# Transposed tiles of the adjacency matrix kept in HBM and read back in the last two graph layers

**Trace summary.** One profiled execution on the slowest core, in us unless ns is written; L12 is line 12 of the kernel. 1 busy time (PEld: TensorE's weight loads), 2 busy tenths in 40 slices (PEclk: granted clock), 3 DMA queues, 4 the chain that ended last, 5 costly groups with the idle time before them and its releaser, 6 DMA issues.

```text
span 1553.3 us, 24666 instructions
## 1 busy us (share of the span) xinstructions
PE 1364.2 (88%) x8966; PEld 1174.1 (76%) x8966; DVE 1194.8 (77%) x2041; ACT 1025.4 (66%) x1836; POOL 435.8 (28%) x1303
## 2 busy tenths in 40 slices
PE   5368998999849989989998999999999499999990
PEld 3257776888749888888888888888888388888880
DVE  4889995787699999999995667777776456666662
ACT  3467775444559989988995566666666456666661
POOL 0101002000000111011101036666666635555446
PEclk9679999999959999999999999999999899999995
DMA  9999875565344444444445455555555445555520
GB/s 333 395 371 369 309 264 193 199 241 195 128 150 176 163 163 163 163 163 163 163 163 218 163 217 205 188 204 217 217 196 191 156 159 221 218 217 217 219 94 14
DMA packets 77274, 316.81 MB, mean 204 GB/s; under 512 B 3296, under 2 KB 12640, under 8 KB 73056
## 3 DMA queue, kind: packets, MB, share of 16 engines
q1 hardware_dynamic: 76432, 315.11, 54.5%
q10 hardware_dynamic: 720, 0.13, 0.0%
HBM read 313.13 MB, written 2.10 MB: 203 GB/s over the span
## 4 chain that ended last, share of the span: by engine, by line
PE 44%; DVE 29%; POOL 16%; issue 4%; DMA 3%; SPq 2%; ACT 2%; POOLq 0%; ACTq 0%
PE TP L461 9%; PE TP L562 7%; PE OT L482 5%; DVE ring L1240 5%; PE OT L483 5%; PE OT L484 5%; DVE ring L1230 5%; DVE R L1236 4%; POOL ps L1358 4%; PE OT L585 4%; PE OT L587 3%; PE OT L586 3%; DMA ring<-in_adj_dram 3%; POOL spare L1296 2%; DVE e_beside L1240 2%
## 5 line engine op out<-in xcount | busy, mean ns | idle before, releaser
L1050 DVE TENSOR_TENSOR lo<-TP,hi 128x512 fp32r<-128x512 f32 x512 | 349.3, 688 | 184.9 <-ACT hi L741 181.7
L741 ACT ACTIVATE hi<-TP 128x512 fp32r<-128x512 f32 x512 | 301.9, 596 | 214.2 <-PE TP L461 213.7
L623 PE MATMUL OT<-H,ET 128*128 128x128 f32 x2048 | 288.7, 285 | 38.9 <-ACT ET L870 37.8
L461 PEld LDWEIGHTS TP<-idf,ring 128*128 128x128 f32 x2048 | 255.6, 140 | 67.8 <-issue 0.2
L461 PE MATMUL TP<-idf,ring 128*128 128x128 f32 x2048 | 306.5, 272 | 0.0
L623 PEld LDWEIGHTS OT<-H,ET 128*128 128x128 f32 x2048 | 255.4, 196 | 62.3 <-ACT ET L870 58.4
L702 ACT ACTIVATE hi<-TP 128x512 fp32r<-128x512 f32 x256 | 151.6, 598 | 145.8 <-PE TP L562 140.1
L1006 DVE TENSOR_TENSOR lo<-TP,hi 128x512 fp32r<-128x512 f32 x256 | 172.4, 686 | 63.9 <-ACT hi L702 60.6
L562 PEld LDWEIGHTS TP<-idf,ring 128*128 128x128 f32 x1024 | 132.8, 146 | 59.4 <-DMA ring<-in_adj_dram 17.3
L562 PE MATMUL TP<-idf,ring 128*128 128x128 f32 x1024 | 158.8, 280 | 21.3 <-DMA ring<-in_adj_dram 21.2
L870 ACT ACTIVATE ET<-TP 128x512 f32<-128x512 f32 x256 | 143.2, 624 | 14.1 <-PE TP L608 14.0
(11 more groups left out here) (187 smaller groups left out, 2541.6 us busy)
## 6 DMA issues: line engine op xcount, KB each, us to landing
ring<-in_adj_dram SPq DMA_DIRECT2D x144, 2048.0 KB, 8.6
ring<-in_adj_dram SPq DMA_DIRECT2D x4, 1024.0 KB, 5.5
H<-in_L_gnn_inlayer_dram SPq DMA_DIRECT2D x2, 1024.0 KB, 8.1
e_beside<-in_L_gnn_inlayer_dram SPq DMA_DIRECT2D x2, 1024.0 KB, 13.3
out_dram<-X SPq DMA_DIRECT2D x8, 256.0 KB, 6.9
W<-in_L_gnn_W_dram ACTq DMA_DIRECT2D x1, 128.0 KB, 3.8
W<-in_L_gnn_W_dram SPq DMA_DIRECT2D x1, 64.0 KB, 12.4
W<-in_L_gnn_weight_dram SPq DMA_DIRECT2D x1, 64.0 KB, 11.6
```

The costliest lines, as they stand in the source:

```text
L461: mm = pe.transpose(TP[j % BUFS][:, r * P:(r + 1) * P], quarter[c][:, r, (j % QT) * P:(j % QT + 1) * P], idf[:, :])
L623: mm = pe.matmul(OT[i // R4][:, r * P:(r + 1) * P], ET[:, g % BUFS, k, :], H[:, g * R4 + k, :], start=(g == 0 and k == 0), stop=(g == GROU ...
L741: act.activation(hi[:, j % BUFS, :], TP[j % BUFS][:, :], ACT.Copy).then_inc(hi_done, 1)
L1050: dve.tensor_tensor(lo[:, j % BUFS, :], TP[j % BUFS][:, :], hi[:, j % BUFS, :].bitcast(F32), ALU.subtract).then_inc(lo_done, 1)
```

**Timings so far.**

| | before |
|---|---|
| time, median of 3 | 1557.74 us (1557.49 to 1558.85) |
| the profiled execution | 1555.12 us, span 1553.3 us |
| TensorE busy | 1364.2 us (88%) |
| VectorE busy | 1194.8 us (77%) |
| ScalarE busy | 1025.4 us (66%) |
| GpSimd busy | 435.8 us (28%) |
| HBM read / written | 313.13 MB / 2.10 MB |

**Task.**

```python
def _L0_gnn_ref(X, adj, W, b):            # layer 0
    adj_hat = adj + jnp.eye(adj.shape[0], dtype=adj.dtype)
    d_inv_sqrt = 1.0 / jnp.sqrt(jnp.sum(adj_hat, axis=1))
    adj_norm = adj_hat * d_inv_sqrt[:, None] * d_inv_sqrt[None, :]
    return relu(adj_norm @ (X @ W) + b)
...
    # layer 1: coefs = softmax(leaky_relu(adj * (f1[:, None] + f2[None, :])) + bias_mat); vals = coefs @ inlayer
...
def _L2_gnn_ref(x, adj, weight):          # layer 2
    support = d_inv_sqrt[:, None] * adj_hat * d_inv_sqrt[None, :]
    return relu((support @ x) @ weight)
...
def _L3_gnn_ref(x, adj, embed, layer, embed_bias, layer_bias):
    h = h_add(h_mul(x, embed), embed_bias[None, :])
    neigh = exp_map_zero(adj @ log_map_zero(h))
    return h_add(h_mul(concatenate((x, neigh), axis=1), layer), layer_bias[None, :])
```

**Change tried.**

- In layer 0's upper part each turned tile is written back over its place in the ring: every third by GpSimd as hi + lo, the others by ScalarE as a copy of TP. Each finished quarter is stored to a scratch tensor in HBM before its slot is loaded again.
- The pass of layer 2 transposes only the 112 tiles below the diagonal; ScalarE copies these back too, and they are stored. The other tiles are loaded already turned, and ScalarE and VectorE read them from the ring in place of TP.
- The pass of layer 3 loads all tiles turned and has no transposes. Its first two blocks do quarters 0 to 2 first and the fourth quarter of both after that.
- Both passes are unrolled; the steps at which the block work stands are moved (LATE2 from 49 to 54, MOBIUS2 from 33 to 35, W3 from 22 to 25 and others).
- GpSimd's 128 x 1 filler operations are left out, its results signal directly; VectorE's copies through xw and stage are left out.

```diff
+SEQ = ([(1, s, c) for s in range(BLOCKS) for c in range(QUARTERS)]
+       + [(2, s, c) for s in range(2) for c in range(QUARTERS - 1)] + [(2, s, QUARTERS - 1) for s in range(2)]
+       + [(2, s, c) for s in range(2, BLOCKS) for c in range(QUARTERS)])
+def natural_columns(p, s, c):
+    return min(max(R4 * s - QT * c, 0), QT) if p == 1 else 0
+WORK = [(p, s, QT * c + i, q, i < natural_columns(p, s, c)) for q, (p, s, c) in enumerate(SEQ) for i in range(QT)]
...
+            def store0(n):
+                b, c = UNITS0[n]
+                first = max(b * ROWS - c * QCOLS, 0)
+                m = unit_end[n] - RUN_START[BELOW]
+                sp.wait_ge(at_kept, m - POOL_BEFORE[m])
+                sp.wait_ge(at_added, POOL_BEFORE[m])
+                sp.dma_start(at_d[b, c, :, :, first:QCOLS], quarter[n % QUARTERS][:, :, first:QCOLS])\
+                  .then_inc(at_stored[n % QUARTERS], 16)
...
-                    sp.wait_ge(turned, unit_end[n - QUARTERS])
+                    store0(n - QUARTERS)
+                    sp.wait_ge(at_stored[slot], 16 * (n // QUARTERS))
...
+            def slot_free(q):
+                p, s, c = SEQ[q]
+                low = natural_columns(p, s, c)
+                if low:
+                    sp.wait_ge(at_kept, ACT_ABOVE + NATURAL_BEFORE[q * QT + low])
+                    sp.dma_start(at_d[s, c, :, :, 0:low * P], quarter[q % QUARTERS][:, :, 0:low * P])\
+                      .then_inc(at_stored[q % QUARTERS], 16)
+                    sp.wait_ge(at_stored[q % QUARTERS], 16 * STORED_AFTER[q])
+                if low < QT:
+                    sp.wait_ge(lo_done, STEPS + (q + 1) * QT)
...
+                m = k - BUFS - RUN_START[BELOW]
+                if m >= 0 and not on_pool(m):
+                    pe.wait_ge(at_kept, m - POOL_BEFORE[m] + 1)
...
+            def gcn_passes():
+                for n in range(len(WORK) + POST_STEPS):
+                    if n < len(WORK) and WORK[n][4]:
+                        turn(n)
+                    if 0 <= n - LAG < len(WORK):
+                        product(n - LAG)
...
+            def keep_at0(k):
+                if on_pool(k - RUN_START[BELOW]):
+                    return
+                act.wait_ge(lo_done, k + 1)
+                act.activation(unit_of0(k), TP[k % BUFS][:, :].rearrange("p (r m) -> p r m", r=R4), ACT.Copy).then_inc(at_kept, 1)
...
+            def keep_at(n):
+                act.wait_ge(lo_done, STEPS + n + 1)
+                act.activation(unit_of(n), TP[NATURAL_BEFORE[n] % BUFS][:, :].rearrange("p (r m) -> p r m", r=R4),
+                               ACT.Copy).then_inc(at_kept, 1)
...
+                if on_pool(m):
+                    pool.wait_ge(lo_done, k + 1)
+                    pool.tensor_tensor(unit_of0(k), hi[:, k % BUFS, :].bitcast(F32).rearrange("p (r m) -> p r m", r=R4),
+                                       lo[:, k % BUFS, :].bitcast(F32).rearrange("p (r m) -> p r m", r=R4), ALU.add)\
+                        .then_inc(at_added, 1)
```

More of the change, by code:

```diff
@@ L65 @@
     POST0.append(max(RUN_START[BELOW + _o + 1] - RUN_START[BELOW] + LAG + 4, POST0[-1] + POST0_STEPS if POST0 else 0))
+ABOVE = STEPS - RUN_START[BELOW]
+SEQ = ([(1, s, c) for s in range(BLOCKS) for c in range(QUARTERS)]
[4 more added lines that the diff above has]
+WORK = [(p, s, QT * c + i, q, i < natural_columns(p, s, c)) for q, (p, s, c) in enumerate(SEQ) for i in range(QT)]
+NATURAL_BEFORE = list(itertools.accumulate((int(u[4]) for u in WORK), initial=0))
+LAST_OF = {(p, s): n for n, (p, s, _, _, _) in enumerate(WORK)}
+BASE = []
+for _g in range(2 * BLOCKS):
+    BASE.append(LAST_OF[(_g // BLOCKS + 1, _g % BLOCKS)] + 1)
+    if _g > BLOCKS:
+        BASE[_g] = max(BASE[_g], BASE[_g - 1] + 28)
+POST_STEPS = 2 * TILES
 GROUPS = TILES // R4
@@ L103, in build @@
         hT = yw[:, :, :].rearrange("p r n -> p (r n)")
-        stage_hi = sb("stage_hi", [P, R4, F], F32R)
-        stage_lo = sb("stage_lo", [P, R4, F], F32R)
+        sb("room", [P, 3, R4, F])
         oT = [sb(f"oT{e}", [P, ROWS]) for e in range(2)]
@@ L227, in build @@
         turned = sem("turned")
+        at_kept = sem("at_kept")
+        at_added = sem("at_added")
+        at_stored = [sem(f"at_stored{i}") for i in range(4)]
         hi_done = sem("hi_done")
@@ L274, in build @@
         stored = sem("stored")
+        at_d = nc.dram_tensor("at_scratch", (BLOCKS, QUARTERS, P, R4, QCOLS), F32, kind="Internal").ap()
         block = ctx.enter_context(nc.Block())
         ROWTILE_USES = BLOCKS + L0_USES
-        QUARTER_USES = [None,
-                        [ROWTILE_USES + TILES // 2] * 2 + [ROWTILE_USES] * 2,
-                        [ROWTILE_USES + BLOCKS + TILES // 2] * 2 + [ROWTILE_USES + BLOCKS] * 2]
+        uses = [ROWTILE_USES + TILES // 2] * 2 + [ROWTILE_USES] * 2
+        IN_AFTER = []
+        for q, (p, s, c) in enumerate(SEQ):
+            uses[q % QUARTERS] += 2 if 0 < natural_columns(p, s, c) < QT else 1
+            IN_AFTER.append(uses[q % QUARTERS])
+        uses = [L0_USES] * QUARTERS
+        STORED_AFTER = []
+        for q, (p, s, c) in enumerate(SEQ):
+            uses[q % QUARTERS] += 1 if natural_columns(p, s, c) else 0
+            STORED_AFTER.append(uses[q % QUARTERS])
         SUMS_DMAS, CONST_DMAS = 5, 8
-        PER2 = 63
-        PER3 = 47
+        PER2 = 58
+        PER3 = 42
         def tiles_of(t, s):
@@ L328, in column_blocks_below, with unit_of0, on_pool @@
             return min(max(R4 * s - QT * c, 0), QT)
+        def unit_of0(k):
+            b, j = next((b, j1 + k - RUN_START[r]) for r, (b, j1, _) in enumerate(RUNS) if k < RUN_START[r + 1])
+            return quarter[UNITS0.index((b, j // QT)) % QUARTERS][:, :, j % QT * P:(j % QT + 1) * P]
+        def on_pool(m):
+            return m % 3 == 1
+        POOL_BEFORE = list(itertools.accumulate((int(on_pool(m)) for m in range(ABOVE)), initial=0))
+        ACT_ABOVE = ABOVE - POOL_BEFORE[-1]
         def settle(carrier, s, value):
@@ L349, in load @@
                              .rearrange("(r p) m -> p r m", p=P)).then_inc(adj_in[c], 16)
[L351 to L360, removed]
             def quarter_used(s, c):
@@ L401, in _ @@
             for e in range(2):
-                sp.wait_ge(turned, unit_end[len(UNITS0) - QUARTERS + e])
+                store0(len(UNITS0) - QUARTERS + e)
+                sp.wait_ge(at_stored[e], 16 * L0_USES)
                 sp.dma_start(ring[:, e, :], adj_d[e * P:(e + 1) * P, :]).then_inc(adj_in[e], 16)
+            for e in range(2, QUARTERS):
+                store0(len(UNITS0) - QUARTERS + e)
             for u in range(1, TILES // 2):
@@ L414, in after_layer1 @@
                     sp.wait_ge(et_turned, ESTEPS - GROUPS * (4 - c))
-            load_pass(STEPS, after_layer1)
-            load_pass(2 * STEPS, lambda c: sp.wait_ge(turned, 2 * STEPS - TILES + QT * (c + 1)))
+            def slot_free(q):
[8 more added lines that the diff above has]
+                    sp.wait_ge(lo_done, STEPS + (q + 1) * QT)
+            for q, (p, s, c) in enumerate(SEQ):
+                if q < QUARTERS:
+                    after_layer1(q)
+                else:
+                    slot_free(q - QUARTERS)
+                low = natural_columns(p, s, c)
+                if low:
+                    sp.dma_start(quarter[q % QUARTERS][:, :, 0:low * P],
+                                 adj_d[s * ROWS:(s + 1) * ROWS, c * QCOLS:c * QCOLS + low * P]
+                                 .rearrange("(r p) m -> p r m", p=P)).then_inc(adj_in[q % QUARTERS], 16)
+                if low < QT:
+                    sp.dma_start(quarter[q % QUARTERS][:, :, low * P:QCOLS], at_d[s, c, :, :, low * P:QCOLS])\
+                      .then_inc(adj_in[q % QUARTERS], 16)
             out_v = out_d.rearrange("(t p) f -> p t f", p=P)
@@ L454, in _, with turn, product @@
                 mm.then_inc(f_done, 1)
[L456 to L459, removed]
+            def turn(n):
+                _, _, j, q, _ = WORK[n]
+                i, m = j % QT, NATURAL_BEFORE[n]
+                if i == 0:
+                    pe.wait_ge(adj_in[q % QUARTERS], 16 * IN_AFTER[q])
+                if m >= BUFS:
+                    pe.wait_ge(at_kept, ACT_ABOVE + m - BUFS + 1)
                 for r in range(R4):
-                    mm = pe.transpose(TP[j % BUFS][:, r * P:(r + 1) * P],
-                                      quarter[c][:, r, (j % QT) * P:(j % QT + 1) * P], idf[:, :])
+                    mm = pe.transpose(TP[m % BUFS][:, r * P:(r + 1) * P],
+                                      quarter[q % QUARTERS][:, r, i * P:(i + 1) * P], idf[:, :])
                 mm.then_inc(turned, 1)
-            def product(p, s, e, j, first_block):
+            def product(n):
+                p, s, j, _, _ = WORK[n]
+                e = s % 2
                 y_hi, y_lo = FEATURES[p]
-                if first_block and j % R4 == 0:
+                if s == 0 and j % R4 == 0:
```

(151 more changed lines are left out.)

123 lines of the change are left out of this document (54 added, 69 removed).

**Outcome.** The edit cost 2.6% of the run time.

The kernel became slower: 1598.41 us median (1595.46 to 1601.73) against 1558.3 us (1557.49 to 1559.95). The ratio is 1.0257, 95% interval 1.0234 to 1.0279. The profiled execution has a span of 1599.9 us against 1553.3.

A forecast was written before the change was run, and what follows sets the result against it. TensorE was taken to bound the two later adjacency passes, with VectorE and ScalarE as the next limit. The terms -57 - 25 - 12 - 7 + 20 = -81 gave 1477 us, stated as 1480, range 1445 to 1530 us.

The forecast's parts named there:

- Layer 0's upper part: Layer 0's upper part: loads of 37.7 MB become 75.5 MB of traffic, 191 us at 395 GB/s against about 175; 20 us lost.
- ScalarE has room for the copies: Layer 0's upper part: ScalarE, busy 76 of 140 us, has room for 96 copies.
- Last pass without its transposes: Pass of layer 3: 256 steps fall from about 300 us to 243, at 0.95 us a step; 57 us saved.
- the fill between the passes: Between the last two passes TensorE works 25.6 of 40 us; the new order of first steps fills this, 12 us saved.
- VectorE's and ScalarE's busy time as the next limit: Last pass: without transposes, VectorE needs 158.2 us for 201 steps (0.79 a step), ScalarE 151.2 (0.75).
- The pass before it: Pass of layer 2, about 307 us: 112 steps keep transposes and gain a 0.6 us ScalarE copy; 25 us saved, not 45.
- The block-by-block sum by ScalarE: Pass of layer 2: ScalarE's need per block plus VectorE's floor of 26.5 us sums to 262 us for the pass.
- load and store together as a cost of the last blocks: Pass of layer 2: last blocks load and store together near 395 GB/s, so 25 us saved is counted, not 45.
- Tail and attention: Tail and attention: the dropped GpSimd fillers and VectorE copies give 7 us.
- The strongest way to slower, TensorE at half its clock: TensorE with gaps gets half its clock, three products take about 1.28 us a step; end near 1590 us; slower overall 0.08.

**Why the prediction was wrong.**

The forecast was 81 us faster, 1480 us, range 1445 to 1530. The kernel took 1598 us, 2.6% more than before. The main cause is the order of the DMA queue in layer 0's upper part: each store of a 2 MB quarter to HBM is waited for, 14.4 us, before the next load goes out. With the next store issued ahead of that wait, and nothing else changed, the kernel took 1538.3 us against 1555.5 before, 1.2% faster. A second cost, the slowing of GpSimd's chain of small operations in the last pass, is nearly as large: with it alone taken away the kernel took 1554.1 us. The forecast by its terms:

- **Layer 0's upper part, forecast +20 us, measured +80.** This step failed the most. The forecast named the double traffic and the queue's wait, but took its price from bandwidth (75.5 MB at 395 GB/s). Bandwidth was not the bound: the stage ran at 260 GB/s. The price had to come from one round of the queue: a store and a load in flight together, 14.4 us for the store to land, for a quarter whose eight steps took about 10 before. By runs, counted to the start of layer 1: the order costs 68 us (62.5 of the whole span, as layer 1 gives some back), the stores themselves 10, the copies by ScalarE and GpSimd 2 (with the stores left out layer 1 began 2.0 us later than before). With the stores issued ahead the 144 steps took 198 us, near the 191 that the forecast had from bandwidth: its +20 would have covered a queue in the better order (+12 by that run), not the one that was built.
- **ScalarE has room for the copies.** Right: those 2 us.
- **Last pass without its transposes, forecast -57, measured about 0; the fill between the passes, forecast -12, measured -24.** The sum is -25. The first 64 steps, which hold the fill (a new order of steps, so that TensorE has work while the features of the last blocks come in), took 77.2 us for 101.4; the other 192 took 225.2 us for 225.6, 1.17 us a step, although their transposes were gone. The forecast put VectorE's and ScalarE's busy time as the next limit and allowed 0.95 us a step. It left out GpSimd, whose chain of 128 x 4 operations each block waits for, and it did not see that the change slows this chain. VectorE's subtraction had one input in PSUM and now has both in SBUF; GpSimd's small TENSOR_SCALAR went from 0.23 to 0.59 us and its TENSOR_TENSOR from 0.20 to 0.30. With one of VectorE's inputs from PSUM again (stale values, same work) the operations took 0.23 and 0.24 us, the period of a block (28 steps in the new order, 32 before) 28.1 us for 33.4, and the pass 256.7 us for 302.4. The missing term is this one, 46 us. That this run's pass is 70 us shorter than before the change, where the forecast had 69, is partly luck: a step took 1.00 us and not 0.95, and the stall that the fill removed was larger than the 12 us allowed for it (a step took 1.19 us before, so the steps account for about 47 us and the stall for about 23, an estimate).
- **The pass before it, forecast -25, measured +4.** The same chain cost about 20 us: with a PSUM input for most of its steps the pass took 310.4 us for 331. The block-by-block sum by ScalarE (24 us plus 2.4 times the block's number) was the wrong limit for the early blocks, which took 44 to 45 us where it had 29 to 34. Without copies and stores the pass took 312.8 us, with the last block at 37.9 us for 49.9. The forecast had load and store together as a cost of the last blocks: in the last one the chain of waits is mostly stores, of 18.5, 14.5 and 14.0 us one behind the other, so here too it is the queue's order that shows and not a rate of bytes (293 GB/s in that block). The order of the queue in this pass was not changed in a run.
- **Tail and attention, forecast -7, measured -12.** About 6.5 of the 12 come from the late start of layer 1: with the stores issued ahead layer 1 took 409.8 us for 412.9 before, and the tail 36.4 for 39.3, together -6. That is near the forecast; which of the dropped operations brought it was not run.
- **The strongest way to slower, TensorE at half its clock, about 1590 us.** Near the measured time but for another reason. TensorE's granted clock was 0.92 in the last pass, and in a steady block it went from 0.85 to 1.00 once GpSimd's operations were fast again, with TensorE's work the same: the clock followed the gaps. Its share of the cost by itself was not measured.

The errors share one form. Steps and bytes were priced by busy time and by the best rate seen, and the sum of waits around a loop (queue, store, load; VectorE, GpSimd, ScalarE) was not walked through once.

How far the two costs add when both are taken away was not run.

**What to carry to other kernels.**

When a buffer in a ring is stored before it is loaded again, price one round of the issuing queue (store landing, then load) against the time that the engines need for one buffer, and let the queue issue the next store before it waits for the last: here this alone turned 2.6% slower into 1.2% faster. When the bounding engine's work is taken away, look for the serial chain that comes next, also on an engine that is busy half the time, and ask whether moving another engine's operand from PSUM to SBUF slows it. When two periods are compared, count the steps in each first: here 33.4 us for 38.0 looked like a gain and was none, 28 steps for 32.

**What the runs showed of the hardware.**

- VectorE's time for the 128 x 512 subtraction does not depend on the place of the first input (0.688 us from PSUM, 0.687 from SBUF), but GpSimd's time does: beside the second its TENSOR_TENSOR and TENSOR_SCALAR operations from ps to ps (128 x 4) take 0.30 and 0.59 us, beside the first 0.20 to 0.24. Not every group is fast beside the first: two small groups of the run with a PSUM input still took 0.61 and 0.70 us. The Trainium skill, "SBUF — State Buffer", section "Who interferes with whom", states that a VectorE instruction with two SBUF inputs contends with a GpSimd instruction that reads SBUF; the run with a PSUM input agrees (22.83 to 16.73 us of GpSimd time in a block).
- The wait for a store is a wait of the queue: the next load went out 0.02 us after the store had landed. The Trainium skill, "DMA: Bandwidth & Descriptors", section "Anatomy of one DMA — SWDGE (gpsimd) path", says that a semaphore wait is done by the issuing sequencer and not by the DMA engines; the issues at 365.90 and 395 us agree.
- A 2 MB store issued 0.5 us behind a load landed in 14.6 us and the load in 10.3 (260 GB/s over the stage). With the next store issued ahead, so that a store and two loads overlapped, the stage moved 357 GB/s, stores landed in 8.8 us and loads in 13.9.
